# Cross-attention with a feed-forward layer on one core: the preparation of a batch moved against its attention

**Profile.** The page is one execution under the profiler, slowest core; times in us unless marked ns, Lnnn a source line. Parts: engine busy times, 40 slices in busy tenths (PEclk is TensorE's granted clock), DMA queues, the critical chain, the costliest instruction groups (busy, mean ns, idle before and its releaser), DMA issues.

```text
span 229.7 us, 5244 instructions
## 1 busy us (share of the span) xinstructions
PE 196.4 (86%) x1667; PEld 136.7 (60%) x1667; DVE 172.3 (75%) x409; ACT 132.2 (58%) x283; POOL 116.4 (51%) x125
## 2 busy tenths in 40 slices
PE   7774977899599969998799969997999879888981
PEld 2541743576377847776478747875777656545540
DVE  5891886647957784999499969987999598654583
ACT  2621331587358944895198639864895557796111
POOL 7759269026532686249534756476448602440530
PEclk9999796899979997999799999999999999999997
DMA  5999967979995959476949489977986685100111
GB/s 173 345 279 138 146 116 115 146 116 114 148 99 86 122 138 118 78 91 115 189 88 99 110 171 125 98 129 162 132 111 108 139 129 63 46 1 3 46 46 46
DMA packets 29954, 27.11 MB, mean 118 GB/s; under 512 B 3568, under 2 KB 29936, under 8 KB 29936
## 3 DMA queue, kind: packets, MB, share of 16 engines
q1 hardware_dynamic: 29936, 26.89, 71.4%
HBM read 5.77 MB, written 2.10 MB: 34 GB/s over the span
## 4 chain that ended last, share of the span: by engine, by line
PE 42%; DMA 17%; DVE 15%; SPq 13%; ACT 6%; issue 6%; DVEq 0%; ACTq 0%
DMA ksm<-kp 14%; PE ps_m L908 9%; SPq L333 9%; PE ps_s L880 7%; PE ps_t L896 7%; PE ps_m L830 5%; PE ps_m L840 5%; PE ps_m L926 3%; DVE negmax L669 3%; DVE qp L656 2%; SPq L346 2%; SPq L347 2%; DMA bk_s<-in_bk 2%; PE ps_m L918 2%; PE ps_m L868 2%
## 5 line engine op out<-in xcount | busy, mean ns | idle before, releaser
L669 DVE TENSOR_REDUCE negmax<-ps_s 128x2 f32<-128x512 f32 x128 | 84.9, 683 | 31.7 <-PE ps_s L880 31.4
L592 ACT ACTIVATE probs<-ps_t 128x512 f32<-128x512 f32 x128 | 74.2, 592 | 45.3 <-PE ps_t L896 45.0
L880 PE MATMUL ps_s<-ksm,qsm 112*128 112x256 bf16 x256 | 50.6, 282 | 15.4 <-DMA ksm<-kp 13.6
L896 PE MATMUL ps_t<-qst,kst 98*128 98x256 bf16 x256 | 50.5, 280 | 3.4 <-DMA qst<-shift_lo 2.5
L880 PEld LDWEIGHTS ps_s<-ksm,qsm 112*128 112x128 bf16 x256 | 24.4, 101 | 23.7 <-issue 11.6
L908 PE MATMUL ps_m<-probs,vx 128*32 128x256 f32 x512 | 36.4, 404 | 1.2 <-ACT probs L592 1.1
L896 PEld LDWEIGHTS ps_t<-qst,kst 98*128 98x128 bf16 x256 | 19.5, 99 | 22.3 <-issue 12.3
L418 POOL TENSOR_TENSOR rstd<-ve,half_neg 128x2 f32<-128x2 f32 x16 | 11.2, 698 | 35.1 <-DVE ve L609 35.1
L445 POOL TENSOR_TENSOR onT_t<-onT,onT_cut 128x512 fp32r<-128x512 f32 x7 | 9.0, 1280 | 27.3 <-DVE onT_cut L624 27.3
L908 PEld LDWEIGHTS ps_m<-probs,vx 128*32 128x32 f32 x512 | 14.0, 112 | 14.0 <-issue 8.4
L439 POOL TENSOR_TENSOR ctx_t<-ctx_s,ctx_cut 128x512 fp32r<-128x512 f32 x8 | 10.2, 1280 | 23.4 <-DVE ctx_cut L624 23.4
(11 more groups left out here) (105 smaller groups left out, 362.6 us busy)
## 6 DMA issues: line engine op xcount, KB each, us to landing
qst<-qp SPq DMA_DIRECT2D x48, 128.0 KB, 5.3
kst<-kp SPq DMA_DIRECT2D x48, 128.0 KB, 4.9
qsm<-qp SPq DMA_DIRECT2D x24, 128.0 KB, 4.2
ksm<-kp SPq DMA_DIRECT2D x24, 128.0 KB, 4.1
ctx_s<-in_ctxT SPq DMA_DIRECT2D x8, 256.0 KB, 3.9
out<-x_s SPq DMA_DIRECT2D x7, 256.0 KB, 2.2
x_s<-in_x SPq DMA_DIRECT2D x1, 1536.0 KB, 7.8
x_s<-in_x SPq DMA_DIRECT2D x2, 256.0 KB, 3.3
```

Source lines behind the costliest of these rows:

```text
L592: nc.scalar.activation(probs[:, s % RING, :], ps_t[s % 2][:].rearrange("p k q -> p (k q)"), ACT.Exp, scale=SCALE).then_inc(exp_done, 1)
L669: nc.vector.tensor_reduce(negmax[:, h // TURN, s, h % TURN:h % TURN + 2], scored[:], axis=AX.X, op=ALU.max, negate=True).then_inc(s_read, 1)
L880: last = nc.tensor.matmul(ps_s[filled_bank][:, j, :], qsm[b.par][0:SMALL_ROWS, h, s * P:(s + 1) * P], ksm[b.par][0:SMALL_ROWS, h, :], star ...
L896: last = nc.tensor.matmul(ps_t[h % 2][:, k, :], kst[b.par][0:STACK, h, k * P:(k + 1) * P], qst[b.par][0:STACK, h, :], start=True, stop=True)
```

**Timings so far.**

| what | value |
|---|---|
| median of 3 runs | 230.15 us |
| profiled execution, its own time | 231.47 us |
| its span in the profile | 229.7 us |
| PE busy (matmul) | 196.4 us, 86% |
| DVE busy | 172.3 us, 75% |
| ACT busy | 132.2 us, 58% |
| POOL busy | 116.4 us, 51% |
| chain that ended last: DMA ksm<-kp | 14% of the span |
| chain that ended last: SPq L333 (issuing the small stacks) | 9% |
| chain that ended last: PE, all lines | 42% |

**Computes.**

```python
def attn(query, key, value):                     # query = layernorm(x), key = value = ctx
    q, k, v = heads(query @ Wq + bq), heads(key @ Wk + bk), heads(value @ Wv + bv)
    a = softmax(einsum('bhqd,bhkd->bhqk', q, k) * 16 ** -0.5)
    return einsum('bhqk,bhkd->bhqd', a, v).reshape(8, 256, 256) @ Wo + bo
x = x + attn(layernorm(x), ctx, ctx)
x_int = clip(round(layernorm(x) / scale), -127, 127)
x = x + einsum('bsi,oi->bso', x_int * scale, ternary_weight - 1.0) + bf
```

**Change tried.** The pipeline becomes one iteration deeper. A batch's statistics, its `1/sqrt` and the two parts of its context (`ctx_h`, `ctx_t`, now two buffers each) are made in iteration `i` for batch `i+3` (`fore`), at slots 10 to 13. The normalisation of batch `i+2` is then at slot 0, its k projected at slots 1 and 2, its q at slots 4 and 6 (k stood at 8 and 9, q at 6 and 7). The bf16 head of k is made at slot 4 (it was 11), that of q stays at slot 8. SyncE copies the small stack of k before that of q and before the first shift rows. v is projected at slots 8 and 9 of `new`, the residual sums move into the next iteration, and some slots of `y`, `ffn`, `onT` and the outputs move by one or two. The three weight cuts share one buffer. The hardware loop over four iterations is gone: all 13 iterations are written out.

```diff
 SHARED = (
-    (("v", 1), ("norm1", -1), ("onT", -1), ("k", 2), ("y", -1)),
+    (("k", 2), ("norm1", -1), ("onT", -1), ("v", 1), ("y", -1)),
...
-FIRST, LAST = -2, BATCHES + 1
-LOOP = (2, 6)
+FIRST, LAST = -3, BATCHES + 1
+ATTENDED = {5: 0, 10: 1, 14: 2}
+TAKEN = {6: 0, 11: 1, 15: 2}
...
+    for n in range(FIRST, LAST + 1):
+        iteration(Batch(n))
...
-        ctx_h, ctx_t = sb("ctx_h", [P, DT, SEQ], F32R), sb("ctx_t", [P, DT, SEQ], F32R)
+        ctx_h, ctx_t = two("ctx_h", [P, DT, SEQ], F32R), two("ctx_t", [P, DT, SEQ], F32R)
... SyncE
+                    small_stack("k", ksm, K_PARTS, 0, prep)
+                    small_stack("k", ksm, K_PARTS, 1, prep)
                     small_stack("q", qsm, Q_PARTS, 0, prep)
                     small_stack("q", qsm, Q_PARTS, 1, prep)
                 if new.exists():
                     shift_rows(new, 0)
-                if prep.exists():
-                    small_stack("k", ksm, K_PARTS, 0, prep)
-                    small_stack("k", ksm, K_PARTS, 1, prep)
... GpSimd, after the work for fed
+                if prep.exists():
+                    mid_part("k", prep)
+                    lo_part("k", prep)
+                    mid_part("q", prep)
+                if last.exists() and is_split(last):
+                    on_tail(last)
...
+                    lo_part("q", prep)
...
+                    context_tail(fore)
... ScalarE
+                    if s == 0 and prep.exists():
+                        prep_normalise(prep)
...
-                    if s == 4 and prep.exists():
+                    if s == 3 and prep.exists():
                         copy_out("xnT", xnT[:].rearrange("p t s -> p (t s)"), ps["xnT"][:], xnT_made, prep)
+                        project_out("k", bk_s, prep)
...
+                    if s == 11 and new.exists():
+                        values(new)
+                    if s == 13 and fore.exists():
+                        context_head(fore)
... VectorE
+                    if s == 0 and prep.exists():
+                        prep_shift(prep)
+                    if s == 0 and fed.exists():
+                        residual_sums(fed)
+                    if s == 4 and prep.exists():
+                        hi_part("k", prep)
...
+                    if s == 10 and fore.exists() and not starts(fore):
+                        context_cut(fore)
-                    if s == 11 and prep.exists():
-                        hi_part("k", prep)
+                    if s == 12 and fore.exists():
+                        prep_sums(fore)
+                    if s == 13 and fore.exists():
+                        statistics(st1, mv1, ve1, st1_made, mv1_made, ve1_made, fore)
... TensorE
-                    if s == 1 and new.exists():
-                        project_tokens("v", (ctx_h, ctx_t), (wv_h, wv_t), 1, i)
+                    if s in (1, 2) and prep.exists():
+                        project_k(s - 1, i, prep)
+                    if s == 2 and prep.exists():
+                        pe.wait_ge(xn_made, ST * (prep.n + 1))
+                        turn("xnT", lambda t, d: xn[:, t, d * P:(d + 1) * P], ident, ps["xnT"][:], i)
-                    if s in (6, 7) and prep.exists():
+                    if s in (4, 6) and prep.exists():
-                        project("q", wq_s, xnT, s - 6, i)
+                        project("q", wq_s, xnT, s // 2 - 2, i)
-                    if s in (8, 9) and prep.exists():
-                        project_k(s - 8, i)
+                    if s in (8, 9) and new.exists():
+                        project_tokens("v", (ctx_h[new.par], ctx_t[new.par]), (wv_h, wv_t), s - 8, i)
-                    if s == 15 and prep.exists():
-                        project_tokens("v", (ctx_h, ctx_t), (wv_h, wv_t), 0, i + 1)
```

More of the change, by code:

```diff
@@ L73, with __init__ @@
 class Batch:
-    def __init__(self, half, par):
-        self.half, self.par = half, par
-        self.n = half * 2 + par
+    def __init__(self, n):
+        self.n = n
+        self.half, self.par = n // 2, n % 2
     def __add__(self, off):
-        t = self.par + off
-        return Batch(self.half + t // 2, t % 2)
+        return Batch(self.n + off)
     def exists(self):
-        return not isinstance(self.n, int) or 0 <= self.n < BATCHES
+        return 0 <= self.n < BATCHES
 def wait(engine, sem, value):
@@ L102 @@
 S_BANKS = 3
[L105 to L110, removed]
 def starts(b):
-    return isinstance(b.n, int) and b.n == 0
+    return b.n == 0
 def ahead(b):
-    return isinstance(b.n, int) and b.n == 1
+    return b.n == 1
 def ends(i):
-    return isinstance(i.n, int) and i.n == BATCHES
+    return i.n == BATCHES
 def late_outputs(b):
-    return isinstance(b.n, int) and b.n == BATCHES - 2
+    return b.n == BATCHES - 2
 def is_split(b):
-    return not isinstance(b.n, int) or b.n < BATCHES - 1
-FIRST, LAST = -2, BATCHES + 1
-LOOP = (2, 6)
+    return b.n < BATCHES - 1
+FIRST, LAST = -3, BATCHES + 1
+ATTENDED = {5: 0, 10: 1, 14: 2}
+TAKEN = {6: 0, 11: 1, 15: 2}
 def filled_before(kind, i):
@@ L149, in filled_before, with schedule @@
     return next((e for e in earlier if e[1].exists()), None)
[L152 to L163, removed]
+def schedule(iteration):
+    for n in range(FIRST, LAST + 1):
+        iteration(Batch(n))
 def build(nc, x, ctxT, wq, bq, wk, bk, wv, bv, wo, bo, wfT, bf, act_scale, out):
@@ L349, in iteration @@
             def iteration(i):
[L350 to L354, removed]
+                new, last, prep, fore, fed = i + 1, i + -1, i + 2, i + 3, i + -2
+                if fore.exists() and fore.n > 1:
+                    sp.wait_ge(ctx_t_made, new.n + 1)
+                    sp.dma_start(ctx_s[fore.par][:], ctx_d[:, :, fore.n]).then_inc(ctx_in[fore.par], 16)
                 if new.exists():
@@ L376, in iteration @@
                         sp.dma_start(out_d[:, fed.n], x_s[:, fed.n]).then_inc(stored, 16)
-            schedule(sp, iteration)
+            schedule(iteration)
             sp.wait_ge(stored, 16 * (BATCHES - 1 + ST))
@@ L459, in iteration @@
                         nc.gpsimd.tensor_tensor(x2b[:, s], x2[:, s], bf_s[:], op=ALU.add).then_inc(x2b_made, 1)
+                if prep.exists():
[4 more added lines that the diff above has]
+                    on_tail(last)
+                if starts(prep):
+                    zeros_for_q()
+                    zeros_for_k()
+                if prep.exists():
+                    lo_part("q", prep)
+                if starts(new):
+                    pool.wait_ge(lo_made["q"], 2)
+                    ones()
+                if fore.exists():
+                    if starts(fore):
+                        power(ve1, ve1_made, rstd1_made, rstd1, fore)
+                    context_tail(fore)
                 if last.exists():
@@ L467, in iteration @@
                         nc.gpsimd.tensor_tensor(xbo[:, s], x_s[:, last.n, s], attn_bias[:], op=ALU.add).then_inc(xbo_made, 1)
[L468 to L484, removed]
+                if fore.exists() and not starts(fore):
+                    power(ve1, ve1_made, rstd1_made, rstd1, fore)
+            schedule(iteration)
         @block.scalar
@@ L546, in iteration @@
             def iteration(i):
-                new, last, prep, fed = i + 1, i + -1, i + 2, i + -2
+                new, last, prep, fore, fed = i + 1, i + -1, i + 2, i + 3, i + -2
                 for s in range(HEADS):
+                    if s == 0 and prep.exists():
+                        prep_normalise(prep)
                     if s == 2 and last.exists():
                         take_o(last, GROUPS - 1)
-                    if s == 2 and new.exists():
-                        values(new)
                     if s == 2 and i.exists():
                         shift_first(i, 1)
-                    if s == 3 and prep.exists() and not ahead(prep):
-                        prep_normalise(prep)
-                    if s == 4 and prep.exists():
+                    if s == 3 and prep.exists():
                         copy_out("xnT", xnT[:].rearrange("p t s -> p (t s)"), ps["xnT"][:], xnT_made, prep)
-                    if s in (6, 11, 14) and i.exists():
-                        take_o(i, s // GROUP - 1)
-                    if s == 7 and prep.exists():
[L562 to L567, removed]
+                        if starts(prep):
+                            act.wait_ge(wk_in, 32)
+                        project_out("k", bk_s, prep)
+                    if s in TAKEN and i.exists():
+                        take_o(i, TAKEN[s])
+                    if s == 7 and prep.exists():
                         if starts(prep):
@@ L570, in iteration @@
                         project_out("q", bq_s, prep)
+                    if s == 8 and last.exists():
+                        copy_out("onT", onT[:].rearrange("p t s -> p (t s)"), ps["onT"][:], onT_made, last)
+                    if s == 8 and starts(prep):
+                        weight_head("v", wv_h)
```

(102 more changed lines are left out.)

92 lines of the change are left out of this document (36 added, 56 removed).

**Forecast.** TensorE near 20.8 us was taken to bound the period, at 21.3. Four slow iterations at 3.1 plus two fast at 0.9 give 14 us at best, 10 otherwise; 12 off 230.15 makes 218, range 213 to 227.

**Effect.** Slower: a run takes 4.1% more time than it did.

The changed kernel took 241.37 us (median of 10 runs, 238.40 to 244.98), the kernel before 231.51 us beside it (10 runs): ratio 1.041, 95% interval 1.035 to 1.047. The change made it slower by 4%. Five of twelve executions of the changed kernel, the profiled one among them, took over 1.5% longer than its fastest, and the ratio leaves such executions out.

What follows compares the result with a forecast made beforehand.

Steps and rivals of the forecast that it cites:

- The mechanism it was built on: Iteration boundary: rough scores wait for k's last small copy, up to 2.2 us; k's parts seven slots sooner remove this.
- the prologue should come out about even: Ahead of iteration 0: one long fill less before the first copies, but q's middle part waits on GpSimd; no net change.
- The period is bounded by TensorE near 20.8 us, and I take 21.3: Iteration at full clock: TensorE's work bounds it, 0.5 us added for coupling with VectorE; 0.9 us back from 22.20.
- Iterations at clock 0.93 "give back 3.1": Four slow iterations: each gains 3.1 us if the boundary wait caused the clock dip, about 2 if not.
- The tail keeps its work: End of the kernel: its work stays as before, with no gain or loss put on it.
- The sentence on the other side: Every iteration: new wait on ScalarE near slot 3 or for q's copies, clock still dips, 234 us; slower by over 1%: 0.08.
- the latency of k's small copies (4.2 us): Small stack of k: each copy takes 4.2 us, so the last should land some slots before the boundary.

**Why the prediction was wrong.**

The forecast was 218 us, 12 us faster, in a range of 213 to 227; the kernel took 241.37 beside 231.51. The main cause is the start: the first shifted scores began 8.3 us later than before, and the forecast had put nothing there.

The mechanism it was built on is real. It said that the boundary between iterations waits for the last copy into the small stack of k, and that an earlier k takes this wait away. The waits, 13.6 us in the trace of before, are gone; with only the copy order put back, the changed kernel went to 251.61 us, 9.4% over the kernel before, and 16.4 us of such waits returned. The forecast went wrong in what it took to remain.

**The step that failed most: "the prologue should come out about even".** The prologue is all that comes ahead of iteration 0. It came out 8.3 us longer, of 11.9 between the two spans: the first shifted scores began at 45.5 us instead of 37.2 (45.2 in a second trace of the same start). This is the largest part of the loss and it is shown by the traces. Three things are visible in it. q's first copy is issued at 18.0 us instead of 12.7, as k now goes first; putting q ahead of k again for batch 0 brought it to 16.0 only, so the order of the two is 2.0 of these 5.3 us. The eighteen copies that build batch 0's stacks land by 37.5 us instead of 32.4. The shift rows follow three more copies of batch 1: they are issued 5.6 us later and land 5.4 us after their issue instead of 2.7, and the two differences make the 8.3.

What makes the start slow is not settled beyond that. Earlier fills and an earlier cut of the second context, the old copy order up to iteration 0 (with an earlier context load and moved filler), and the old order of q and k for batch 0 on all engines were each tried, and the first shifted scores stayed between 46.6 and 48.6 us. In all of them the copies of the whole stacks of batch 0 (`qst`, `kst`) landed 1.06 us apart or more, where the kernel before and its written-out form had 0.78 to 0.86. Why the rate differs is open. Open too is why the changed kernel with its next context load moved one iteration sooner took 236.88 us, 2.9% over the kernel before: its first shifted scores came no sooner, at 45.6 us.

One piece of the loss is settled, and it is a price of iteration 0: seven filler matmuls (matmuls on zeros that keep TensorE busy), 3 us, ran after the wait for the shift rows. Moved ahead of it, the kernel took 239.10 us, 2.2% over the kernel before instead of 4.1%. In the order of before the same filler hid a wait. A piece of code that the diff does not touch had changed its price.

**"The period is bounded by TensorE near 20.8 us, and I take 21.3".** The period is the time of one iteration at full clock, and it was 22.6. Without the boundary wait, 1.3 us of the 22.2 us iteration that the forecast started from, it did not get shorter. Beside the kernel before with its loop written out, whose iterations took 21.8 to 22.1 us with a wait of about 1 us in each, it got longer. TensorE met waits inside: 0.5 us for VectorE's part of the shift ahead of the transpose at slot 2, 0.3 and 0.2 at others. Its busy time rose from 20.8 to 21.5 with the same matmuls, and VectorE's from 19.9 to 20.7. That the two are nearly full was said, and 0.5 us was too little for it. How the 1.3 us between 21.3 and 22.6 divide over the slots was not tried.

**Iterations at clock 0.93 "give back 3.1".** The two read in both traces, iterations 2 and 3, gave back 1.1 and 1.9. The 1.9 is not the new order's: with its loop written out and nothing else changed, the kernel before took 21.9 us for iteration 3 instead of 24.6, less than the 22.7 of the changed kernel. As a whole it took 228.38 us, 2.4% less than with the loop. The forecast gave the written-out loop no term at all. It hid the true cost of the rest of the change, 1.041 / 0.976 = 1.067.

**"The tail keeps its work".** Its work, yes; but iteration 6 took 21.6 us instead of 19.0. Without a wait at its start it reached slot 8 sooner than the shift rows, behind six copies, could land: 2.3 us of idle and a stretch at half clock (1.2 GHz). In four other variants of the changed kernel this wait was 2.4 to 2.5 us, the clock stayed full, and the iteration took 20.1 to 20.3 us; so the wait costs about 1.2 us of it and the clock, where it falls, the rest. With iteration 6's rows issued ahead of the copies of q's whole stack they came in time, and the wait moved to the last copy of k's stack, 2.2 us one iteration later, 239.12 us in all. A wait that was taken out at one place was waiting at the next.

**The sentence on the other side** said that a new wait in every iteration would bring 234 us. The direction was right and the place for the most part wrong: small new waits in every iteration there are, but the ones that cost most are ahead of iteration 0 (4.0 us), ahead of iteration 1 (3.3 us) and in iteration 6, and they are for shift rows in the DMA queue.

What ties these three together is the queue. Every iteration sends 18 stack copies of 128 KB. Those of iterations 2, 3 and 4 land within 19.3, 17.5 and 15.0 us, of 22.6 to 23.1 us that an iteration takes, and the small shift rows land in their turn behind them. The page "DMA: Bandwidth & Descriptors" of the Trainium skill, in "Queues, rings and completion order", says that SyncE owns one ring on each of the 16 DMA engines and that each ring's descriptors are consumed in order; the trace agrees, with shift rows of 4 KB landing 5.4 us after their issue at the first boundary and 6.5 us at the next. The forecast read the latency of k's small copies (4.2 us) from the kernel before and took it as fixed, when it depends on what stands ahead: the median over all of them rose from 4.1 to 6.8 us.

**What to carry to other kernels.**

When a steady iteration loses a wait, list what else arrives by the same queue shortly before the boundary, and how many copies then stand ahead of it: the latency read in the old order is no constant. Price the start of a pipeline step by step, as a deeper pipeline and a new order change it most, and look at filler work tuned to waits that move. Split a diff that holds a mechanical part (a loop written out) from its idea; here the part priced at nothing gave 2.4%, and the rest cost 6.7%.

**What the runs showed of the hardware.**

- The loop over four iterations cost 5 us in all against written-out code (228.38 against 233.69 us), in a kernel of five engines with their own loops. The traces show 3.9 us at two iterations, the first of them with a fall of the granted clock that the written-out kernel doesn't have; the loop's own mechanism was not isolated.
- Copies of 128 KB between SBUF tiles, in packets of 1 KB, landed 0.8 us apart in some stretches and 1.05 to 1.1 in others, with the DMAs full in both (151 and 124 GB/s). At the start of the two kernels in the order of before it was 0.8 to 0.9, at that of every changed one over 1.0. Moving the load from HBM ahead of them did not change it.
- Behind idle times of 2 to 4 us the granted clock was at times at half (1.2 GHz): the changed kernel had 27 us at half clock ahead of the tail, the kernel before 21, the written-out one 17. The same place can go either way: with the 2.3 to 2.6 us wait in iteration 6, the clock fell in three traces of the changed kernel and its variants and stayed full in four.
